# A loop over six pairs of batches written out with constant wait values, and the order of the waits of an operation changed

**Profiler page.** One profiled execution on the slowest core, in us unless ns is written; L12 is line 12 of the kernel. 1 busy time (PEld: TensorE's weight loads), 2 busy tenths in 40 slices (PEclk: granted clock), 3 DMA queues, 4 the chain that ended last, 5 costly groups with the idle time before them and its releaser, 6 DMA issues.

```text
span 758.1 us, 11747 instructions
## 1 busy us (share of the span) xinstructions
PE 708.2 (93%) x3298; PEld 551.8 (73%) x3298; DVE 629.5 (83%) x1399; ACT 447.4 (59%) x907; POOL 371.9 (49%) x502
## 2 busy tenths in 40 slices
PE   1988999999999999999999999999999999988886
PEld 1766877877777777787777777777777877766564
DVE  4987698996999788996989968997889958888796
ACT  4554666656756486565666477564855656644764
POOL 1144347554466446654475544564466534754422
PEclk9999999999999999999999999999999999998999
DMA  8441303013031301113030120303011120302002
GB/s 227 128 132 29 83 1 84 1 41 99 0 83 28 98 12 55 28 28 111 0 83 0 50 89 0 83 28 106 5 55 28 28 83 1 83 14 70 1 1 56
DMA packets 15864, 40.40 MB, mean 53 GB/s; under 512 B 4192, under 2 KB 4704, under 8 KB 15840
## 3 DMA queue, kind: packets, MB, share of 16 engines
q1 hardware_dynamic: 13376, 39.07, 18.7%
q10 hardware_dynamic: 2464, 1.06, 0.8%
HBM read 31.73 MB, written 8.39 MB: 53 GB/s over the span
## 4 chain that ended last, share of the span: by engine, by line
PE 42%; DVE 23%; issue 16%; ACT 8%; POOL 8%; DMA 2%; DVEq 1%; ACTq 0%; POOLq 0%; SPq 0%
PE z L1232 6%; PE z L1235 5%; PE z L1238 5%; POOL fs L603 4%; PE work L1388 4%; DVE cs L1899 2%; DMA x_in<-in_x_dram 2%; PE work L1370 2%; PE work L1394 2%; POOL per_row L539 2%; PE work L1395 2%; PE work L1376 2%; PE work L1400 2%; ACT gt L931 2%; PE work L1367 2%
## 5 line engine op out<-in xcount | busy, mean ns | idle before, releaser
L539 POOL TENSOR_TENSOR per_row<-per_row,minus_half 128x2 f32<-128x2 f32 (+1 forms) x47 | 41.2, 878 | 123.2 <-DVE per_row L1951 67.2
L913 ACT ACTIVATE prob<-work,per_row 128x512 f32<-128x512 f32 x60 | 40.5, 686 | 32.8 <-DVE per_row L1996 32.8
L603 POOL TENSOR_TENSOR fs<-fs 128x512 f32<-128x512 f32 x24 | 37.9, 1577 | 41.6 <-ACT fs L838 41.6
L853 ACT ACTIVATE gt<-res,per_row 128x512 f32<-128x512 f32 x32 | 22.9, 715 | 59.1 <-DVE per_row L1946 58.8
L1232 PE MATMUL z<-xt_hi,wf_hi 128*128 128x512 f32 x128 | 54.4, 425 | 0.0
L1232 PE MATMUL z<-xt_hi,wr_hi 128*128 128x512 f32 x128 | 53.0, 414 | 0.0
L1232 PE MATMUL z<-xt_hi,wc_hi 128*128 128x512 f32 x128 | 51.7, 404 | 0.0
L1238 PE MATMUL z<-xt_lo,wf_hi 128*128 128x512 f32 x128 | 50.6, 396 | 0.7 <-DVE xt_lo L1860 0.7
L1255 PE MATMUL work<-wo_hi,pt_hi 128*128 128x512 f32 x128 | 50.9, 397 | 0.1
L1235 PE MATMUL z<-xt_hi,wr_lo 128*128 128x512 f32 x128 | 50.9, 398 | 0.0
L1238 PE MATMUL z<-xt_lo,wr_hi 128*128 128x512 f32 x128 | 50.8, 397 | 0.0
(11 more groups left out here) (284 smaller groups left out, 2278.1 us busy)
## 6 DMA issues: line engine op xcount, KB each, us to landing
res<-in_x_dram SPq DMA_DIRECT2D x32, 256.0 KB, 4.0
cx<-in_ctx_dram SPq DMA_DIRECT2D x30, 256.0 KB, 3.7
out_dram<-fin SPq DMA_DIRECT2D x30, 256.0 KB, 3.1
x_in<-in_x_dram SPq DMA_DIRECT2D x14, 512.0 KB, 7.0
x_in<-in_x_dram ACTq DMA_DIRECT2D x2, 512.0 KB, 6.7
prob<-in_L_attn_Wf_dram SPq DMA_DIRECT2D x1, 1024.0 KB, 9.7
res<-in_L_attn_Wr_dram SPq DMA_DIRECT2D x1, 1024.0 KB, 13.1
prob<-in_L_ffn_weight_dram SPq DMA_DIRECT2D x1, 1024.0 KB, 5.5
```

The source lines that it names most:

```text
L539: pool.tensor_tensor(out_ap, in_ap, minus_half[:, 0:width], ALU.pow).then_inc(done, 1)
L603: pool.tensor_tensor(fs[:, 0, :], fs[:, 0, :], fs[:, e, :], ALU.add).then_inc(hsq_done, 1)
L913: act.activation(u.prob[:, k, :], u.scores[k][:, :], ACT.Exp, bias=u.nmax[:, k:k + 1], accum_out=u.rsum[:, k:k + 1]).then_inc(u.exp_done, 1)
```

**Timings so far.**

| what | before |
|---|---|
| median of 3 runs | 759.72 us |
| the profiled execution, time / span | 759.9 us / 758.1 us |
| granted TensorE clock, mean over the span | 0.992 |
| busy: PE, DVE, ACT, POOL | 708.2 us (93%), 629.5 (83%), 447.4 (59%), 371.9 (49%) |
| chain that ended last | PE 42%; DVE 23%; issue 16%; ACT 8%; POOL 8% |
| instructions in the trace | 11747 |

**Computes.**

```python
# 1: gated recurrence along the 256 positions, as an associative scan
r = silu(x @ Wr); f = sigmoid(x @ Wf); c = silu(x @ Wc)          # x normalized
h = associative_scan((fa, ca), (fb, cb) -> (fa*fb, fb*ca + (1-fb)*cb))
x = x + r * rmsnorm(h, ln_scale) @ Wo
# 2: cross attention over the 512 columns, latent size 128
theta = theta_w @ ctx + theta_b; phi = phi_w @ x + phi_b; g = g_w @ x + g_b   # x normalized
t = softmax(theta^T phi) @ g^T;  t = relu(layernorm over all of t)
x = x + out_w @ t + out_b + ctx
# 3: feed-forward with ternary weights
x = x + layernorm(layernorm(x)) @ ternary(weight) + bias
```

**Change tried.** On all five engines the hardware loop over steps 1 to 6 becomes a Python loop, so that the six steps stand one behind the other in the program, with constants in every wait. In the places that the diff shows the order of the waits ahead of an operation is changed: the one that ends last is written first, and the one written first is carried by the operation itself, while the others stand as instructions ahead of it. For gate() on ACT the wait on z_mm moves ahead of the other waits (new function gate_ready), and fin_sum waits on bias_done only for the first element. The loop is replaced in the same way on POOL, ACT, PE and DVE.

```diff
--- before.py
+++ after.py
@@ -343,11 +343,11 @@
         def up_ready(eng, t, l):
 
             if l == 1:
+                eng.wait_ge(up0_c, t * KT + KT)
                 eng.wait_ge(up0_f, t * KT + KT)
-                eng.wait_ge(up0_c, t * KT + KT)
             else:
+                eng.wait_ge(up_c, t * (TOP - 1) + (l - 1))
                 eng.wait_ge(up_f, t * (TOP - 1) + (l - 1))
-                eng.wait_ge(up_c, t * (TOP - 1) + (l - 1))
 
         def up_product_c(eng, t, l):
 
@@ -365,8 +365,8 @@
         def up_join(eng, t, l):
 
             fa, ca, fb, cb, product = up_nodes(l)
+            eng.wait_ge(up_g, t * (TOP - 1) + l)
             eng.wait_ge(up_t, t * (TOP - 1) + l)
-            eng.wait_ge(up_g, t * (TOP - 1) + l)
             eng.tensor_tensor(cb, product, cb, ALU.subtract).then_inc(up_c, 1)
 
         def down_nodes(l):
@@ -516,7 +516,7 @@
                 store(SB, n1)
 
             start()
-            with sp.Fori(1, PAIRS - 1) as i:
+            for i in range(1, PAIRS - 1):
                 step(i, True)
             step(PAIRS - 1, False)
             tail(2 * PAIRS - 2, 2 * PAIRS - 1)
@@ -546,16 +546,16 @@
 
             def even_g(t, e):
 
+                pool.wait_ge(c_done, t * KT + (e + 1))
                 pool.wait_ge(f_less_done, t * KT + (e + 1))
+                pool.tensor_tensor(even_half(gs, e), even_half(gs, e), even_half(cs, e), ALU.mult).then_inc(g0_done, 1)
+
+            def up0_product_c(t, e):
+
+                fa, ca, fb, cb, product = of_tile(up_nodes(0), e)
+                need(pool, SA.fx_lo_done, t * QT + (e // 2 + 1 - ST))
                 pool.wait_ge(c_done, t * KT + (e + 1))
-                pool.tensor_tensor(even_half(gs, e), even_half(gs, e), even_half(cs, e), ALU.mult).then_inc(g0_done, 1)
-
-            def up0_product_c(t, e):
-
-                fa, ca, fb, cb, product = of_tile(up_nodes(0), e)
                 pool.wait_ge(f_done, t * KT + (e + 1))
-                pool.wait_ge(c_done, t * KT + (e + 1))
-                need(pool, SA.fx_lo_done, t * QT + (e // 2 + 1 - ST))
                 pool.tensor_tensor(product, fb, ca, ALU.mult).then_inc(up0_t, 1)
 
             def up0_product_f(t, e):
@@ -574,11 +574,11 @@
                 else:
                     pool.wait_ge(top_c, before + n)
                 pool.tensor_tensor(product, ca, cb, ALU.subtract).then_inc(top_diff, 1)
+                pool.wait_ge(top_diff, before + (n + 1))
                 if n:
                     pool.wait_ge(top_f, t * (LEVELS - TOP - 1) + n)
                 else:
                     pool.wait_ge(up_f, t * (TOP - 1) + (TOP - 1))
-                pool.wait_ge(top_diff, before + (n + 1))
                 pool.tensor_tensor(product, product, fb, ALU.mult).then_inc(top_part, 1)
                 pool.wait_ge(top_part, before + (n + 1))
                 pool.tensor_tensor(cb, cb, product, ALU.add).then_inc(top_c, 1)
@@ -614,8 +614,8 @@
 
             def ctx_low(u, n, s):
                 m = u.at(n)
+                pool.wait_ge(u.ctx_hi_done, m * ST + (s + 1) + u.before.ctx_hi_done)
                 need(pool, u.ffn_mm, m * ST, u.before.ffn_mm)
-                pool.wait_ge(u.ctx_hi_done, m * ST + (s + 1) + u.before.ctx_hi_done)
                 ctx_lower(pool, u, s)
 
             def ctx_plus(u, n, b, s):
@@ -637,8 +637,9 @@
 
             def fin_sum(u, n, b, s):
                 m = u.at(n)
-                pool.wait_ge(bias_done, 1)
                 pool.wait_ge(u.x2_done, m * ST + (s + 1) + u.before.x2_done)
+                if n == 0:
+                    pool.wait_ge(bias_done, 1)
                 if u is SA:
                     need(pool, stored, n * 32)
                 pool.tensor_tensor(u.fin[:, s, :], res[:, b * ST + s, :], bias_bc[:, :], ALU.add).then_inc(u.fin_done, 1)
...
@@ -797,23 +798,27 @@
                 act.activation(wq[:, k, :], W[k][:, :], ACT.Copy).then_inc(wq_done, 1)
 
             def xt_high(t, k):
+                act.wait_ge(xt_mm, t * KT + (k + 1))
                 if k < KT - 1:
                     need(act, xt_free, t * (KT - 1) + (k + 2 - KT) if not isinstance(t, int) or t > 0 else 0)
                 else:
                     need(act, z_mm, t * len(GROUPS))
-                act.wait_ge(xt_mm, t * KT + (k + 1))
                 act.activation(xt_hi[:, k, :], XT[k][:, :], ACT.Copy).then_inc(xt_hi_done, 1)
+
+            def gate_ready(t, m, e):
+                act.wait_ge(z_mm, t * len(GROUPS) + (TURN[m, e] + 1))
 
             def gate(t, m, e, tile, done):
                 turn = TURN[m, e]
-                act.wait_ge(z_mm, t * len(GROUPS) + (turn + 1))
                 act.activation(tile[:, e, :], Z[turn % 3][:, :], ACT.Tanh, scale=0.5).then_inc(done, 1)
 
             def gate_r(t, e):
+                gate_ready(t, R, e)
                 need(act, rh_lo_done, t * KT + (e + 1 - KT))
                 gate(t, R, e, r2, tr_done)
 
             def gate_f(t, e):
+                gate_ready(t, F, e)
                 if e == 0:
                     need(act, hsq_mm, t)
                 else:
@@ -829,6 +834,7 @@
                 act.activation(fs[:, e, :], fs[:, e, :], ACT.Copy, bias=0.5, scale=0.5).then_inc(f_done, 1)
 
             def gate_c(t, e):
+                gate_ready(t, C, e)
                 need(act, rh_done, t * KT + (e + 1 - KT))
                 need(act, sq_done, t * KT + (e + 1 - KT))
                 gate(t, C, e, cs, tc_done)
@@ -925,8 +931,8 @@
 
             def square_c(u, n, b, s):
                 m = u.at(n)
+                act.wait_ge(u.c_mean_done, m * ST + (s + 1) + u.before.c_mean_done)
                 act.wait_ge(u.relu_lo_done, m + 1 + u.before.relu_lo_done)
-                act.wait_ge(u.c_mean_done, m * ST + (s + 1) + u.before.c_mean_done)
                 need(act, u.c_sq_done, m * ST + s, u.before.c_sq_done)
                 act.activation(u.gt[:, :], res[:, b * ST + s, :], ACT.Square, bias=u.c_mean[:, s:s + 1],
                                accum_out=u.c_ve[:, s:s + 1]).then_inc(u.c_sq_done, 1)
...
@@ -2062,8 +2068,8 @@
 
             def residual_2(u, n, b, o):
                 m = u.at(n)
+                dve.wait_ge(u.out_mm, m * ST + (o + 1) + u.before.out_mm)
                 dve.wait_ge(u.cx_done, m * ST + (o + 1) + u.before.cx_done)
-                dve.wait_ge(u.out_mm, m * ST + (o + 1) + u.before.out_mm)
                 dve.scalar_tensor_tensor(out=res[:, b * ST + o, :], in0=u.mixed[o][:, :],
                                          scalar=out_bc[:, o:o + 1], in1=u.cx[:, o, :],
                                          op0=ALU.add, op1=ALU.add, accum_out=u.c_sum[:, o:o + 1])\
...
```

More of the change, by code:

```diff
@@ L743, in _ @@
             start()
-            with pool.Fori(1, PAIRS - 1) as i:
+            for i in range(1, PAIRS - 1):
                 step(i, True)
@@ L1187, in _ @@
             start()
-            with act.Fori(1, PAIRS - 1) as i:
+            for i in range(1, PAIRS - 1):
                 step(i, True)
@@ L1776, in _ @@
             start()
-            with pe.Fori(1, PAIRS - 1) as i:
+            for i in range(1, PAIRS - 1):
                 step(i, True)
@@ L2447, in _ @@
             start()
-            with dve.Fori(1, PAIRS - 1) as i:
+            for i in range(1, PAIRS - 1):
                 step(i, True)
```

**Predicted.** In the loop TensorE was taken as nearly full (86.40 us of 88.00), in step 7 a chain through other engines as setting the pace. Gains of 3.2 + 0.6 = 3.8 us gave 756.0 us, 8 in 10 between 750.5 and 760.5.

**After the run.** Run time went down by 1.0%.

The changed kernel takes 751.33 us (median of 4 runs, 750.88 to 752.27) beside 759.55 us before: a ratio of 0.9895, 95% interval 0.9876 to 0.9914, 8.2 us less. The profiled execution took 752.27 us.

A forecast was written before the change was run, and what follows sets the result against it.

The forecast's parts named there:

- the longer code: Code about two and a half times as long: an unhidden 3.7 us fetch per step, 782 us; given little chance.
- the price of constants, read from step 7: Mean of squares to second g transposition: step 7, already constant, 0.29 us shorter; 0.54 us a step, 3.2 over six.
- Scaling by length: Takes 0.29 us per 47.57 us of a loop step over all 88.14 us: 0.54 us a step.
- The upper bound: Rest of step 7, 86.6 us, is 1.5 us under a loop step; six times that, 9 us, at most.
- The order of the waits, put at 0.1 us a step: Waits' order acts on few operations of the chain; estimated 0.1 us a step, under 1 us over eight steps.

**Why the prediction was right in kind and too small by half.**

The direction was right, and one of the two mechanisms that brought the gain: constants take away the register work behind the waits, and nothing is seen to be lost to the longer code (0.68 MB loaded instead of 0.27). The time fell from 759.55 to 751.33 us. The forecast was 756.0 us, a gain of 3.8; the gain was 8.2. The other mechanism, a collision between GpSimd and VectorE, stood nowhere in the forecast.

**The main cause.** In each step, TensorE's mean of squares is followed by a chain from engine to engine: a power on GpSimd, the residual on VectorE, its square on ScalarE, a second power on GpSimd, a 128x2 operation on VectorE, the normalization on ScalarE, and TensorE's next projection, which waits for it. A step fell from 88.15 to 86.77 us, and 0.97 us of these 1.38 lie in this chain of 15 us, from the mean of squares to the first transposition of g (g is one of the attention's projections; ScalarE copies it, then TensorE transposes it). The loop cost time there in two ways.

The larger one is the collision. GpSimd's 1.3 us subtraction started 0.06 us ahead of the 128x2 operation, which then took 1.25 us instead of 0.16 while ScalarE waited for it. With loop, registers and order left as they were, and only the subtraction held back behind that operation, a step took about 87.65 us and the kernel 754.94 us beside 759.36: 0.5 us of the 1.38. In the changed kernel GpSimd starts the subtraction later (0.84 us after the power before it instead of 0.67), behind the 128x2 operation. Why it does is not shown; the change was not made for it, and that it ended the collision is luck.

The other is the register instruction itself. In the loop, the instruction that works out a wait's value stood between the wait that ends last and the operation, on VectorE, ScalarE and GpSimd, and made a hop 0.14 to 0.17 us longer (1.22 us instead of 1.05 from power to residual, 1.81 instead of 1.67 from residual to square, 2.91 instead of 2.74 from square to power). These hops and the shorter way from TensorE's projection to ScalarE's copy of g (2.57 us instead of 2.93) are partly hidden behind ScalarE's own work; what is left is about 0.45 us. With only the collision removed the chain took 14.71 us, with constants alone and the waits in their old order 14.30.

The remaining 0.3 us a step lie in the scan's way from the second image's attention to the next mean of squares. The constants alone and the new order alone each bring 0.23 to 0.24 us there; which wait it is was not followed.

**The step that failed: the price of constants, read from step 7.** I took 47 us of a loop step and the same 47 us of step 7, found 0.29 us between them, and scaled them to 0.54 us a step. Measured with constants alone: 1.11 us. The stretch began at the mean of squares, and the chain behind that mean belongs to the end of the step before. For step 7 this end still ran inside the loop, with its registers and the collision (the 128x2 operation at 618.32 us took 1.25 us as in the other steps). Only its last hop, the copy of g on ScalarE, lay behind the loop, and it took 2.69 us instead of 2.93:

```profile
624.69 0.60 ACT L890 ACTIVATE gt<-work 128x512 f32<-128x512 f32 x1 [0.29 <-PE work L1284]
```

That hop is 0.24 of the 0.29 us. So what I compared was loop with loop just where the time is lost, and straight code with loop where TensorE is the limit and little is to be gained (32.34 us in the loop, 32.27 in step 7). With the chain in straight code, the part from the mean of squares to the first transposition of g falls from 15.23 to 14.26 us; in my comparison it had fallen to 15.01.

**Scaling by length.** Taking 0.29 us per 47 us over the whole step supposed that the loss is spread evenly. It is not: seven tenths of it lie in a sixth of the step.

**The upper bound held, by luck.** Step 7 was 1.5 us shorter than a loop step although it has less work, and I took six times that, 9 us, as the most. The gain came to nine tenths of it. But the 1.5 us did not measure the constants: 1.28 of them lie behind the second transposition of g (39.30 us instead of 40.58), where step 7 has less work, and step 7 still had its own chain in the loop, so that the change shortened it by another 0.99 us.

**The order of the waits, put at 0.1 us a step.** On top of constants it shortens the step from 87.04 to 86.77 us, 0.27 us; in whole times (751.86 and 751.33 us) the intervals overlap. The traces say where it goes again: from the last mean of squares to the end the changed kernel took 62.4 us, with constants alone 60.0. In the changed kernel the 128x2 operation of the last element was held there by an addition of GpSimd, for 1.22 us instead of 0.15, which is 1.1 of the 2.4 us. Most of the rest goes with a stretch of TensorE at the lower clock level, 1.2 GHz, which the other run did not have there: the granted clock was 0.51 from 720.40 to 723.80 us, after ten us (708 to 718) with 8.55 us of matmuls. Alone, with the loops kept, it brought 753.95 us, more than half of the gain, chiefly because one of the swapped pairs made the subtraction start 0.03 us behind the small operation. The gains of the two parts of the change do not add up, since each removes the same collision.

**TensorE.** That it is 93% busy led me to compare landmarks of TensorE alone. With its loop kept and the other engines' loops written out the kernel took 752.38 us: nearly all of the gain is theirs.

**What to carry to other kernels.**

Price an effect where the chain waits, not over a stretch of an engine that is full, and look on which side of a loop's edge each end of the compared stretch lies. Where a loop has waits against registers, see which instruction takes the wait that ends last: it is best the operation itself, and in the loop that can mean writing it last, where with constants it is written first. Look through short operations for those that take several times their usual time in every pass: one wait on the engine that gets in the way was worth about half as much here as writing out five loops (0.5 us a step beside 1.11).

**What the runs showed of the hardware.**

- A 128x2 operation of VectorE with both inputs in SBUF took 1.25 us instead of 0.16 when a 128x512 subtraction of GpSimd had started 0.06 us ahead of it, and 0.16 us when the subtraction started 0.03 us behind it. A 128x2 operation with one tensor as input took 1.12 us instead of 0.17 when it started during such a subtraction. Each time the held operation ended with GpSimd's, within 0.03 us. In the tails the same operation was held beside another operation of GpSimd when that was recorded 0.03 to 0.09 us ahead (five kernels, 1.22 to 1.27 us), and not held when it was 0.01 to 0.02 us ahead (three kernels, 0.15 us). A VectorE operation on a PSUM bank and SBUF ran beside the same subtraction in 0.75 us, its usual time.
- Register instructions of 37 to 46 ns lengthened a hop between engines by 0.14 to 0.17 us when they, and not the operation, took the wait that ended last. The copy of g on ScalarE shows it too: its idle time behind TensorE's projection fell from 0.52 to 0.30 us. Before, and after:

```profile
360.51 0.60 ACT L890 ACTIVATE gt<-work 128x512 f32<-128x512 f32 x1 [0.52 <-PE work L1284]
```

```profile
355.70 0.60 ACT L896 ACTIVATE gt<-work 128x512 f32<-128x512 f32 x1 [0.30 <-PE work L1290]
```

The Trainium skill (Perfetto Trace Analysis, Sequencer Loop) states that an engine's instruction is pushed into a queue and waits there for its semaphores, while a control instruction is carried out by the sequencer itself. The traces agree as far as they go: the operation started 0.14 to 0.17 us sooner after the same event when it took the late wait itself.

- Two and a half times as much code was loaded (57 packets instead of 24), and no wait for it shows: steps 2 to 6 of the straight program took 86.77 to 86.81 us each. In the kernel before, TensorE crossed the loop's edge without a gap (its last matmul of one pass and the first of the next started at 264.83 and 265.06 us, as far apart as within a pass); VectorE stood idle for 0.34 us behind its branch (360.19 to 360.53 us).
